# An expert layer and an attention block: zeros on TensorE round a turning of tokens, and four small operations moved to other places or engines

### What is the reference?

```python
xn = layernorm(x, g_in)
q = (xn @ Wq).reshape(b, n, H, DH).transpose(0, 2, 1, 3) * scale
k, v = (kv[..., :DH], kv[..., DH:])            # kv = xn @ Wkv; null key and value put ahead
sim = jnp.einsum('bhid,bjd->bhij', q, k)
sim = sim + bias                               # null_attn_bias | attn_bias
sim = jnp.where(causal_mask, neg, sim)
sim = jnp.where(mask_p[:, None, None, :], sim, neg)
attn = jax.nn.softmax(sim, axis=-1)
out = jnp.einsum('bhij,bjd->bhid', attn, v)
out = out.transpose(0, 2, 1, 3).reshape(b, n, INNER) @ Wo
x = x + layernorm(out, g_out)
```

### What does the change do?

Six matmuls of zeros (128x128 by 128x512, bf16, into a bank not in use) are put ahead of the second turning of tokens and six behind it. The mask row is made by ScalarE ahead of its first copy of turned tokens, no longer by VectorE between two norms. The sum of null_prod per head (wn_ok) moves on VectorE from behind scale_tokens(1) to behind t1_step(5), ahead of the weighted expert steps. The sum of the output weights is made by GpSimd in three halving additions, in null_prod's memory, no longer by one reduction of VectorE in score slot (0, 1, 1). GpSimd's first two rstd come behind its splits, the first causal fill and that sum. In the loop the causal fill for the next pair comes behind the query copies of b = 1, ahead of inverses(p, 1), no longer behind inverses(p, 0).

```diff
+    WARM_TOKENS, WARM_KEYS = 6, 6
@@ GpSimd
-            for q in range(2):
-                rstd_of(q + 1, slice(q * QT // 2, (q + 1) * QT // 2))
             pool.wait_ge(wn_ok, 1)
             pool.wait_ge(vw_step, 3)
             pool.tensor_copy(vw_hi[:], vw[:]).then_inc(vw_step, 1)
...
             causal(0, 0)
 
+            pool.wait_ge(ld["wo"], 16)
+            pool.tensor_tensor(null_prod[:, 0:4 * C], wo_sb[:, 0:4 * C], wo_sb[:, 4 * C:8 * C], ALU.add).then_inc(wo_half, 1)
+            pool.wait_ge(wo_half, 1)
+            pool.tensor_tensor(null_prod[:, 0:2 * C], null_prod[:, 0:2 * C], null_prod[:, 2 * C:4 * C], ALU.add).then_inc(wo_half, 1)
+            pool.wait_ge(wo_half, 2)
+            pool.tensor_tensor(wo_sum[:], null_prod[:, 0:C], null_prod[:, C:2 * C], ALU.add).then_inc(wo_sum_ok, 1)
+            for q in range(2):
+                rstd_of(q + 1, slice(q * QT // 2, (q + 1) * QT // 2))
...
                     if following(p, b):
                         queries_one(*following(p, b))
+                    if b == 1 and p + 1 < PAIRS:
+                        causal(1 - par, j + par)
                     inverses(p, b)
-                    if b == 0 and p + 1 < PAIRS:
-                        causal(1 - par, j + par)
@@ ScalarE
+            act.wait_ge(ld["mask"], 16)
+            nc.scalar.activation(k_lo[D:D + 1, :], keep_row[D:D + 1, :], ACT.Copy, bias=NEG, scale=-NEG).then_inc(mask_ok, 1)
             act.wait_ge(ld["norm"], 32)
             tokens_hi(0, bank[4])
@@ VectorE
             t1_step(5)
+            dve.wait_ge(null_prod_ok, 1)
+            nc.vector.reduce_sum(vw[:, D:VW], null_prod[:].rearrange("p (h d) -> p h d", d=D), AX.X).then_inc(wn_ok, 1)
...
             scale_tokens(1)
-            dve.wait_ge(null_prod_ok, 1)
-            nc.vector.reduce_sum(vw[:, D:VW], null_prod[:].rearrange("p (h d) -> p h d", d=D), AX.X).then_inc(wn_ok, 1)
             tokens_lo(0, bank[4])
             norm_tokens(2)
-            dve.wait_ge(ld["mask"], 16)
-            nc.vector.tensor_scalar(k_lo[D:D + 1, :], keep_row[D:D + 1, :], -NEG, NEG, ALU.mult, ALU.add).then_inc(mask_ok, 1)
             norm_tokens(3)
...
-                        if (p, b, i) == (0, 1, 1):
-                            dve.wait_ge(ld["wo"], 16)
-                            nc.vector.reduce_sum(wo_sum[:], wo_sb[:].rearrange("p (a c) -> p c a", c=C), AX.X).then_inc(wo_sum_ok, 1)
@@ TensorE
             keys(0, bank[0])
             values_made(0, bank[2])
+            keep_warm(WARM_TOKENS, bank[1])
             tokensT(1, bank[3])
+            keep_warm(WARM_KEYS, bank[1])
```

More of the change, by code:

```diff
@@ L186, in moe_then_attention_program @@
         wq_hi_ok, wq_split, rstd_ok, gap_ok, sum_ok = sems("wq_hi_ok wq_split rstd_ok gap_ok sum_ok")
-        inv_rep_ok, wo_sum_ok = sems("inv_rep_ok wo_sum_ok")
+        inv_rep_ok, wo_sum_ok, wo_half = sems("inv_rep_ok wo_sum_ok wo_half")
         inv_out, inv_in = sems("inv_out inv_in", B)
```

### Where does the old version spend its time?

How to read it: one execution, slowest core, us unless ns; L and a number is a source line. 1 busy time by engine, 2 the same in 40 slices (tenths; PEclk the granted TensorE clock), 3 DMA queues, 4 the chain that set the end, 5 groups by cost and what they waited for, 6 DMA issues and landing times.

```text
span 214.5 us, 4139 instructions
## 1 busy us (share of the span) xinstructions
PE 195.5 (91%) x1254; PEld 151.4 (71%) x1254; DVE 172.3 (80%) x501; ACT 131.6 (61%) x372; POOL 60.6 (28%) x153
## 2 busy tenths in 40 slices
PE   7996999959995999999999999989999998999950
PEld 3684789749873686968869778776876977768630
DVE  5688668876599399888889979987988996978485
ACT  2632420526495569779688787867969778786300
POOL 6490002710115031531431423153142105200111
PEclk9999999965599799999999999999999999999995
DMA  5769400000002018108305512810740551001003
GB/s 149 206 140 334 179 2 0 3 0 2 0 0 54 3 53 248 49 6 234 112 6 120 193 39 61 237 52 8 189 148 14 116 183 52 18 36 55 0 12 86
DMA packets 20535, 18.22 MB, mean 85 GB/s; under 512 B 6041, under 2 KB 16418, under 8 KB 20514
## 3 DMA queue, kind: packets, MB, share of 16 engines
q1 hardware_dynamic: 19986, 17.70, 28.7%
q10 hardware_dynamic: 528, 0.26, 0.4%
HBM read 17.19 MB, written 0.77 MB: 84 GB/s over the span
## 4 chain that ended last, share of the span: by engine, by line
PE 81%; DVE 11%; issue 5%; ACT 1%; POOL 1%; POOLq 0%; DVEq 0%; ACTq 0%
PE bank L877 63%; PE bank L1060 16%; DVE hidden L624 1%; DVE wo_sum L853 1%; POOL rstd L389 1%; PE bank L897 1%; DVE q_both L710 1%; DVE q_both L719 1%; POOLq L60 0%; DVE score L648 0%; DVE stats L691 0%; DVE x_sb L831 0%; PE bank L1002 0%; DVE ahead_by L654 0%; DVE k_lo L764 0%
## 5 line engine op out<-in xcount | busy, mean ns | idle before, releaser
L558 ACT ACTIVATE hidden<-neg_s,neg_max 128x512 f32<-128x512 f32 (+3 forms) x128 | 70.7, 554 | 13.5 <-DVE neg_max L785 13.0
L785 DVE CUSTOM_DVE_ANT_0 neg_s<-bank,bias_sb,neg_null_now 128x512 f32<-128x512 f32 (+3 forms) x128 | 65.6, 548 | 15.3 <-PE bank L877 15.3
L877 PE MATMUL bank<-k_hi,q_both 128*128 128x512 f32 (+3 forms) x128 | 47.1, 373 | 5.1 <-DVE neg_max L785 2.8
L1060 PE MATMUL bank<-ident,hidden 128*128 128x128 f32 x320 | 48.8, 276 | 0.5 <-ACT probsT L263 0.3
L877 PE MATMUL bank<-k_lo,q_one 65*128 65x512 f32 (+3 forms) x128 | 39.3, 336 | 0.0
L1060 PEld LDWEIGHTS bank<-ident,hidden 128*128 128x128 f32 x320 | 36.6, 142 | 3.7 <-issue 1.3
L877 PE MATMUL bank<-probsT,v_sb 128*64 128x512 f32 (+3 forms) x256 | 38.0, 439 | 0.0
L263 ACT ACTIVATE probsT<-bank 128x512 f32<-128x512 f32 x40 | 23.8, 594 | 22.9 <-PE bank L1060 22.8
L877 PEld LDWEIGHTS bank<-k_hi,q_both 128*128 128x128 f32 x128 | 25.4, 198 | 13.1 <-issue 7.9
L265 DVE COPY probsT<-bank 128x512 f32<-128x512 f32 x40 | 27.5, 688 | 2.9 <-PE bank L1060 2.9
L877 PEld LDWEIGHTS bank<-probsT,v_sb 128*64 128x64 f32 x256 | 15.8, 136 | 17.5 <-issue 17.5
(11 more groups left out here) (153 smaller groups left out, 251.0 us busy)
## 6 DMA issues: line engine op xcount, KB each, us to landing
bias_sb<-fside_16xSxS_dram SPq DMA_DIRECT2D x8, 512.0 KB, 5.9
inv_wide<-inv_dram SPq DMA_DIRECT2D x30, 128.0 KB, 2.9
bias_sb<-fside_16xSxS_dram SPq DMA_DIRECT2D x8, 384.0 KB, 4.7
bias_sb<-fside_16xSxS_dram SPq DMA_DIRECT2D x8, 256.0 KB, 3.9
bias_sb<-fside_16xSxS_dram SPq DMA_DIRECT2D x8, 128.0 KB, 3.1
wq_sb<-L_cond_Wq_dram SPq DMA_DIRECT2D x1, 512.0 KB, 3.8
wo_sb<-L_cond_Wo_dram SPq DMA_DIRECT2D x1, 512.0 KB, 9.0
out_dram<-x_sb SPq DMA_DIRECT2D x4, 128.0 KB, 1.8
```

The source lines that it names most:

```text
L558: nc.scalar.activation(probs[:, b, h, at_t[t]:at_t[t] + w], neg_s[:, (b + i) % 2, off:off + w], ACT.Exp, bias=neg_max[:, b, h * QT + t:h * ...
L785: nc.vector.tensor_tensor_reduce(out=neg_s[:, (b + i) % 2, off:off + w], in0=S_BANK[(b + i) % 2][:, off:off + w], in1=bias_sb[:, par, h, a ...
L877: return nc.tensor.matmul(o, a, b, start=start, stop=stop, skip_group_check=loose)
L1060: last = nc.tensor.transpose(T_BANK[(b + i) % 2][:, cols(c)], probs[:, b, h, at:at + P], ident[:])
```

### How fast was the old version?

| what | us |
|---|---|
| median of 3 executions (212.81 to 217.11) | 215.5 |
| the profiled execution, its own time | 216.18 |
| its span in the profile | 214.5 |
| TensorE busy | 195.5 (91%) |
| VectorE busy | 172.3 (80%) |
| ScalarE busy | 131.6 (61%) |
| GpSimd busy | 60.6 (28%) |

### Faster or slower?

Run time went down by 3.8%.

The changed kernel took 205.94 us (median of 4, 205.67 to 207.78) against 215.36 us before (median of 4, 212.81 to 217.11), 9.4 us less in the medians. The ratio is then 0.962, interval 0.951 to 0.973, and the means stand 8.2 us apart (206.33 and 214.51). The profiled executions have spans of 204.4 and 214.5 us, 10.1 apart: the one of the kernel before took 216.18 us, 1.6% above the fastest of its kernel, so what is added up from the two traces comes out larger than the usual gain.

The account below looks back on a forecast made before the run. It took a TensorE, VectorE and ScalarE chain as the bound from 47 us, and nearly always busy TensorE behind 72 us. Savings of 4.2 + 0.6 + 1.9 + 1.3 = 8.0 of 215.5 gave 207.5 us, range 203.5 to 212.5.

Parts of the forecast that it names:

- the second fall avoided: Between 66 and 72 us, behind the shortened wait: the clock need not fall once more (0.73 before), giving 1.3 us.
- The size of the first stretch: From 47 to 58.5 us: clock held at 1.00 saves about 4.2 us; mask row ahead of it gains 0.6.
- the clock's term: From 47 to 58.5 us: zeros fill TensorE's holes, the clock stays at 1.00, about 4.2 us saved.
- the mask row's: Ahead of 46.99 us: 0.85 us leaves VectorE's chain, but zeros end near 46.3, so only 0.6 us is gained.
- The pace assumed, VectorE's: From 48 to 56 us: at full clock these 8 us go at VectorE's pace, about 5.1, saving 2.9 us.
- The sum of the output weights: Its 1.95 us on VectorE precede TensorE's 2.84 us wait; without it and the early fill, about 1.0 remains, 1.9 saved.
- Behind 72 us I expect nothing: the later fills are off the path: Behind 72 us, where TensorE is nearly always busy: the moved causal fills gain nothing.
- The null weights' sum: Moving the null sum on VectorE gains nothing, since VectorE had slack there.
- The way to a slower kernel: GpSimd's work ahead of first rstd makes tokens 3 us late, zeros add 2.6, clock falls: 218 us; slower 0.04.
- the first four parts: Gains up to 72 us: clock 4.2, mask row 0.6, output weights' sum 1.9, no later clock fall 1.3; together 8.0.

### Why was the prediction right in its size and missed one source?

**The main cause is TensorE's clock.** In the kernel before, TensorE idled 1.54 us ahead of the second turning of tokens and 0.93 us behind it. The granted clock fell to 0.50 in the first of these holes, near 45 us (a mean of 0.91 from 44 to 45 us, with the turning starting at 44.95; 0.50 is the lower level, 1.2 of 2.4 GHz), and stayed there until about 58.5 us though the engine was full from 47 us on. The zeros kept it at 1.00: that is 3.79 us of the traces' 10.0, and the second fall avoided, near 69 us, is 1.60 more. Without the zeros the changed kernel took 3.2 us more (209.15 against 205.94); put into the kernel before alone they gave 2.2 (212.06 against 214.28, ratio 0.979 to 0.999). The Trainium skill, "TensorE: Matmul & The Clock Gate", section "Part 1: The HAM clock gate", says that the low rate is the state of rest, that activity lifts it, and that there are just two levels; this case's granted clock shows 0.50 and 1.00 and a mean between them only in a stretch where it changed.

**The size of the first stretch** was forecast as 4.2 us for the clock and 0.6 for the mask row off VectorE, together 4.8. The traces give 3.79 and 0.88, together 4.67: the clock's term was sized 0.4 us too large and the mask row's 0.3 too small. The pace assumed, VectorE's, was not quite the limit. At full clock ScalarE was busy 4.00 of 4.00 us from 52 to 56 us, and TensorE waited 0.74 us at 54.33 for its query copy. The mask row was not put back by itself, so its share is not shown alone; the 0.88 is the lead of the first scores (46.99 to 46.11) by all the moves ahead of them, with the zeros' own cost in it. Counted from one product at 39.8 us, the first scores came 6.31 us later in the changed kernel, 6.15 without the zeros and 7.22 in the kernel before with the zeros alone: the moves gave 0.91 and the zeros cost 0.16, where the forecast took 0.85 and about 0.3. (Its 2.6 us for twelve zeros of 0.21 us should be 2.5.)

**The sum of the output weights** off VectorE's chain was forecast at 1.9 us plus 1.3 for a second fall of the clock avoided. The traces give 1.86 and 1.60: TensorE's wait shrank from 2.84 to 0.97 us, and behind it the clock stayed at 1.00. With the sum put back on VectorE alone the kernel took 209.06 us, 3.1 more, and both the wait of 2.83 us and the fall came back: 1.9 us of the 3.1 are the longer wait, and the other 1.2, by difference, go with the clock.

**The step that failed** is "Behind 72 us I expect nothing: the later fills are off the path". The moved causal fill gave 1.86 us there in the profiled executions, and 0.9 to 1.0 in the medians. In the kernel before, GpSimd filled the next pair's bias ahead of copying the next pair's queries. Where the bias rows came late (8.0 and 8.2 us from issue to fill, against 7.0 to 7.4 in the four other pairs), the copies ended at 143.15 and 179.40 us, and TensorE started the scores just behind them, after 0.77 and 0.57 us of idleness. With the fill put back in the changed kernel, a wait of 0.48 us came back and the stretch from the first to the last headsT (VectorE's last product of each pair and batch) grew from 126.48 to 127.93 us (median 206.81, 0.9 more); with the fill alone moved in the kernel before it fell from 128.34 to 126.49 (median 213.70 against 214.71). The medians alone do not settle it: 0.9 lies within the ranges, and the other ratio, 0.997, has an interval of 0.993 to 1.001. The traces do: this stretch takes 126.46 to 126.49 us in all five kernels with the fill moved and 127.39, 127.93 and 128.34 us in the three without. The losses by the fill exceed the waits that the traces name (1.86 us against 0.77 + 0.57), and that difference stays open. The prediction went by TensorE's share, nearly full behind 72 us, and missed 1.3 us of waits in two places, both called "issue". The Trainium skill's "Perfetto Trace Analysis", section "Tensor Engine Instruction (MATMUL, LD_WEIGHTS)", says that GpSimd takes its instructions strictly in order; the trace agrees to within 0.05 us: the copy of queries starts at 141.81, as the fill that waited for a DMA ends (140.38 and 1.48 us of fill make 141.86).

**The null weights' sum** was said to gain nothing, and the trace bears that out: it runs in VectorE's hole ahead of the weighted expert steps, and the step that followed it before, xnT_lo, starts at 38.99 us after and 38.98 before. **The way to a slower kernel**, GpSimd's sums holding up the first rstd, did not come about: they ended at 28.73 us, and rstd started at 34.66 against 34.65.

**The sum.** Forecast 8.0 us, to 207.5; measured 9.4 in the medians, 8.2 in the means behind the ratio, and 10.1 in the profiled spans. The traces add up to 0.88 + 3.79 + 1.86 + 1.60 = 8.13 up to 72 us and 1.9 behind it, from the fill. That the first four parts came to 8.1 in place of 8.0 is in part luck, as their misses (-0.4, +0.3, 0.0 and +0.3) cancel. By the times of kernels with one part put back, the zeros are worth 3.2, the sum with its fall 3.1 and the fill 0.9, and the traces add 0.9 for the moves ahead of the first scores, 8.1 in all. How far the usual gain lies above the forecast is not fixed, as the kernel before varies from 212.6 to 215.8 us in the executions compared.

### What carries over to other kernels?

A short idle of TensorE costs twice where the granted clock falls behind it: price the stretch that follows at the low level, and fill the hole with work that nobody waits for, only as much as holds the clock (here six matmuls ahead of the turning were enough, at 205.53 us, and twelve held the first scores back by 0.2 us). On an engine that works in order, put what depends on a DMA behind what another engine waits for, even if on average it lands in time. When a busy share is near 99%, as TensorE's was behind 72 us here (131.73 of 133.54 us), ask where the rest stands; a wait that the trace calls "issue" and that ends just as another engine's instruction ends is a dependency.

### What did the runs show of the hardware?

- Small holes drop the clock: a hole of 1.54 us did (kernel before), 0.47 and 1.39 us with 0.66 us of turnings between them did, and a single hole of 2.83 us did; 0.76 us behind six zeros and a turning did not, nor did 0.97 us in the changed kernel.
- The fall can come with a lag: in the kernel with the sum back on VectorE the clock was down before the wait of 2.83 us had ended (a mean of 0.96 from 60 to 62 us, the wait ending at 62.29), in the kernel before it fell near 68.7 us, 1.8 us after the wait of 2.84 us, with TensorE busy. The hole of 1.54 us shows both: in the kernel before the clock fell inside it, and with the fill alone moved about 0.7 us behind its end (44.26; a mean of 0.98 from 44 to 45 us).
- Once low, the clock stayed so for 13.5 us in the kernel before while TensorE was full nearly throughout, for 10 us in the kernel without zeros and for 7 in the one with the sum put back; the second spell of the kernel before lasted 3.4 us. Its cost differed between executions of one kernel (207.1 to 209.2 us of span with the sum on VectorE).
- Products of zeros hold the clock: with 12 of them in bf16, 128x512, it stayed at 1.00, and with the first six alone too. Six took 1.48 us.
- GpSimd's addition of 128x512 f32 took 1.29 us, of 128x256 0.74 and of 128x128 0.47; the three, 2.65 us from first start to last end, replaced one reduction of 1.95 us on VectorE and cost nothing, as GpSimd had idled 18.54 us there.
